# Attention's product A from fp16 halves of q and k, and a ring of four slots for the projected rows

**Profiler page.** How to read it: one execution, slowest core, us unless ns; L and a number is a source line. 1 busy time by engine, 2 the same in 40 slices (tenths; PEclk the granted TensorE clock), 3 DMA queues, 4 the chain that set the end, 5 groups by cost and what they waited for, 6 DMA issues and landing times.

```text
span 3158.7 us, 99269 instructions
## 1 busy us (share of the span) xinstructions
PE 3073.3 (97%) x35136; PEld 2703.4 (86%) x35136; DVE 2548.8 (81%) x4369; ACT 1690.9 (54%) x4296; POOL 1469.4 (47%) x2551
## 2 busy tenths in 40 slices
PE   5999999999999999899999999999999999999999
PEld 4888888888888888689889888988788888888888
DVE  7777777887777777477777777777899999999998
ACT  2777777777777777755555555555222222222222
POOL 4555555555555555244444444444444444444443
PEclk9999999999999999999999999999999999999999
DMA  3232332222333222444444444444211111111111
GB/s 86 93 107 106 106 106 104 101 102 105 106 106 106 106 106 103 139 135 148 152 145 151 144 151 146 151 146 131 63 56 55 55 55 55 55 55 55 55 55 46
DMA packets 238786, 319.88 MB, mean 101 GB/s; under 512 B 26996, under 2 KB 172788, under 8 KB 238712
## 3 DMA queue, kind: packets, MB, share of 16 engines
q1 hardware_dynamic: 238712, 318.88, 30.7%
HBM read 184.55 MB, written 134.22 MB: 101 GB/s over the span
## 4 chain that ended last, share of the span: by engine, by line
PE 94%; issue 2%; DVE 1%; ACT 1%; DVEq 0%; ACTq 0%
PE banks L473 36%; PE banks L756 21%; PE banks L1205 7%; PE banks L1176 5%; PE banks L768 4%; PE banks L1201 3%; PE banks L735 3%; PE banks L733 3%; PE banks L1241 3%; PE banks L273 3%; PE banks L1166 2%; PE banks L1302 1%; PE banks L1292 1%; PE banks L1255 1%; PE banks L1261 0%
## 5 line engine op out<-in xcount | busy, mean ns | idle before, releaser
L756 PE MATMUL banks<-ffn_xT_hl,w_hl 128*128 128x128 f16 x12288 | 731.5, 220 | 0.0
L473 PE MATMUL banks<-w_hl,midT_hl 128*128 128x256 f16 x6144 | 712.6, 273 | 5.4 <-DVE low_hl L656 4.8
L756 PEld LDWEIGHTS banks<-ffn_xT_hl,w_hl 128*128 128x128 f16 x12288 | 705.9, 98 | 1.8
L473 PEld LDWEIGHTS banks<-w_hl,midT_hl 128*128 128x128 f16 x6144 | 599.7, 98 | 76.4 <-DVE midT_hl L650 5.5
L629 DVE TENSOR_TENSOR_SCAN runmax<-restart,banks 128x1024 f32<-128x1024 f32 x256 | 585.4, 2287 | 9.9 <-PE banks L735 2.0
L252 POOL TENSOR_TENSOR ffn_var_eps<-ffn_moments,eps_col 128x1 f32<-128x1 f32 x256 | 48.5, 190 | 1038.8 <-DVE ffn_moments L248 1038.8
L650 DVE SCALAR_TENSOR_TENSOR midT_hl<-banks,midT_hl 128x1024 f16<-128x1024 f32 x256 | 312.7, 1221 | 226.2 <-ACT midT_hl L568 226.2
L568 ACT ACTIVATE midT_hl<-banks 128x1024 f16<-128x1024 f32 x256 | 261.4, 1021 | 255.9 <-PE banks L768 255.9
L634 DVE TENSOR_TENSOR step<-runmax 128x1024 bf16<-128x1024 f32 x256 | 314.4, 1228 | 8.9
L280 ACT ACTIVATE ffn_xT_hl<-banks 128x256 f16<-128x256 f32 x256 | 95.6, 374 | 403.9 <-PE banks L273 403.9
L473 PE MATMUL banks<-wqkfv_hl,att_xT_hl 128*128 128x512 f16 (+1 forms) x1536 | 293.1, 327 | 0.0
(11 more groups left out here) (140 smaller groups left out, 6558.8 us busy)
## 6 DMA issues: line engine op xcount, KB each, us to landing
projected<-qkvf_out SPq DMA_DIRECT2D x128, 384.0 KB, 2.4
qkv<-projected SPq DMA_DIRECT2D x128, 384.0 KB, 3.1
gates_d<-gates_out SPq DMA_DIRECT2D x128, 256.0 KB, 2.6
gates<-gates_d SPq DMA_DIRECT2D x128, 256.0 KB, 3.2
x_in<-in_L_attn_x SPq DMA_DIRECT2D x128, 128.0 KB, 2.1
x_res<-in_L_attn_x SPq DMA_DIRECT2D x128, 128.0 KB, 2.1
x<-x_out SPq DMA_DIRECT2D x128, 128.0 KB, 2.0
att_x_res<-x SPq DMA_DIRECT2D x128, 128.0 KB, 2.1
```

Source lines behind the costliest of these rows:

```text
L473: last = nc.tensor.matmul(dst, left(lp, k), right(rp, k), start=(k == 0 and lp == rp), stop=(k == blocks - 1 and lp == 1))
L756: nc.tensor.matmul(mid_ps[t.slot][:, cols], w1_hl[:, wp, k, cols], xT_hl[:, t.ring, xp, k], start=(c % PER_BANK == 0 and k == 0 and wp == xp),
```

**Timings so far.**

| | before |
|---|---|
| measured, median of three | 3160.51 us |
| the profiled execution's own time | 3160.54 us |
| its span in the profile | 3158.7 us |
| PE busy | 3073.3 us (97%) |
| DVE busy | 2548.8 us (81%) |
| ACT busy | 1690.9 us (54%) |
| POOL busy | 1469.4 us (47%) |

**Task.**

```python
def ffn(xf):                      # xf: layernormed tokens, 256 wide
    mask_logits = einsum('bl,lxy->bxy', xf @ m1, m2) + mb
    pick = argmax(mask_logits, axis=-1)
    mid = relu(einsum('ai,aji->aj', xf, w1p[j, pick]))
    return einsum('ai,aij->aj', mid, w2p[j, pick]) + b2

def attention(x):                 # 4 heads, K = V = M = 64
    q, k = swish(x @ Wq), swish(x @ Wk)
    v, f = x @ Wv, log_sigmoid(x @ Wf) / 8
    s = 1 - exp(f)
    # per token: hk = hk * exp(f) + k (x) s;  p = softmax(q * K**-0.5 @ hk)
    #            hv = hv * exp(f) + s (x) v;  o = p @ hv
    return (o * rsqrt(mean(o * o) + 1e-5) * g_norm_w) @ Wo

x = x + 0.5 * ffn(layernorm(x))
x = x + attention(layernorm(x))
x = x + 0.5 * ffn(layernorm(x))
```

**Modification.** k's turned tile is split into an fp16 high half (ScalarE's copy) and an fp16 low half (VectorE's subtraction, `k_low`), and q into halves in the first phase (ScalarE's `q_high`, GpSimd's `q_low`), stored as a fourth row beside q, k and v. Product A is then three fp16 matmuls per head in place of one of fp32. The loops of both products run over the head pairs outside and the two halves of the partitions inside; before it was the other way. ScalarE's copy of k and St is made in two parts. The buffer of projected rows has a ring of four slots with five rows each, and its semaphores are four.

```diff
-        qkvf_out = sb("qkvf_out", [P, 2, 4, d_model])
+        qkvf_out = sb("qkvf_out", [P, 4, 5, d_model])
...
                 def store_projected(t):
-                    after(sp, vf_scaled, t)
-                    after(sp, swish_made, t)
-                    sp.dma_start(projected[t.row], qkvf_out[:, t.slot, 0:3]).then_inc(qkvf_stored[t.slot], 16)
+                    after(sp, q_low_made, t)
+                    sp.dma_start(projected[t.row], qkvf_out[:, t.ring, 0:4]).then_inc(qkvf_stored[t.ring], 16)
...
-                              (store_projected, -6),
+                              (store_projected, -7),
...
+                def q_low(t):
+                    after(pool, q_high_made, t)
+                    q_hl = halves_of(qkvf_out[:, t.ring, 3:4])
+                    nc.gpsimd.tensor_tensor(q_hl[:, 1], qkvf_out[:, t.ring, 0], q_hl[:, 0], ALU.subtract
+                                            ).then_inc(q_low_made, 1)
...
+                def q_high(t):
+                    after(act, swish_made, t)
+                    nc.scalar.activation(halves_of(qkvf_out[:, t.ring, 3:4])[:, 0], qkvf_out[:, t.ring, 0], ACT.Copy
+                                         ).then_inc(q_high_made, 1)
...
                 def scale_vf(t):
                     after(act, vf_projected, t)
-                    after_dma(act, qkvf_stored, t, lag=2)
-                    after(act, S["gate_logsig"], t, lag=2)
+                    after_ring_dma(act, qkvf_stored, t, lag=4)
+                    after(act, S["gate_logsig"], t, lag=4)
...
-                              (swish, -5), (gate_softplus, -5), (gate_high, -6),
+                              (swish, -5), (q_high, -5), (gate_softplus, -5), (gate_high, -6),
...
-            qkv = fb("qkv", [P, 4, 3, D])
+            qkv = fb("qkv", [P, 4, 4, D])
...
-            kT_StT = fb("kT_StT", [P, 4, 2, PAIRS, P])
+            kT_hl = fb("kT_hl", [P, 2, 2, PAIRS, P], f16)
+            StT = fb("StT", [P, 4, PAIRS, P])
...
                 def evacuate_T(t):
                     after(act, S["T_done"], t)
                     after(act, S["B_done"], t, lag=4)
-                    nc.scalar.activation(kT_StT[:, t.ring],
-                                         bank_T[:, :].rearrange("p (n a t) -> p n a t", n=2, a=PAIRS),
-                                         ACT.Copy).then_inc(S["T_made"], 1)
+                    nc.scalar.activation(StT[:, t.ring], pairs_of(bank_T[:, D:2 * D]), ACT.Copy
+                                         ).then_inc(S["T_made"], 1)
+                    after(act, S["A_done"], t, lag=2)
+                    nc.scalar.activation(kT_hl[:, t.slot, 0], pairs_of(bank_T[:, 0:D]), ACT.Copy
+                                         ).then_inc(S["k_high_made"], 1)
...
+                def k_low(t):
+                    after(dve, S["k_high_made"], t)
+                    nc.vector.tensor_tensor(kT_hl[:, t.slot, 1], pairs_of(bank_T[:, 0:D]), kT_hl[:, t.slot, 0],
+                                            ALU.subtract).then_inc(S["k_low_made"], 1)
...
-                return Phase([(divide_o, -2), (decay_Hv, 0), (sum_squares, -2), (scale_logits, 0),
+                return Phase([(divide_o, -2), (decay_Hv, 0), (k_low, 1), (sum_squares, -2), (scale_logits, 0),
...
                     after(pe, S["T_made"], t, lag=1)
+                    after(pe, S["k_low_made"], t, lag=1)
...
-                def head_products(which, left, right, done):
-
-
-                    for z in range(2):
-                        rows = slice(z * HD, (z + 1) * HD)
-                        for a in range(PAIRS):
-                            last = nc.tensor.matmul(pair_ps[:, z, which, a * P:(a + 1) * P],
-                                                    left(rows, a), right(rows, a), start=True, stop=True)
-                    last.then_inc(done, 1)
-
                 def products_A(t):
...
-                    after(pe, S["T_made"], t)
+                    after(pe, S["k_low_made"], t)
 
                     after(pe, S["AB_masked"], t, lag=1)
-                    qT = pairs_of(qkv[:, t.ring, 0])
-                    head_products(0, lambda r, a: kT_StT[r, t.ring, 0, a], lambda r, a: qT[r, a], S["A_done"])
+                    qT = halves_of(qkv[:, t.ring, 3:4]).rearrange("p n (a t) -> p n a t", a=PAIRS)
+                    for a in range(PAIRS):
+                        for kp, qp in ((0, 0), (0, 1), (1, 0)):
+                            for z in range(2):
+                                rows = slice(z * HD, (z + 1) * HD)
+                                last = nc.tensor.matmul(pair_ps[:, z, 0, a * P:(a + 1) * P], kT_hl[rows, t.slot, kp, a],
+                                                        qT[rows, qp, a], start=(kp == qp), stop=(kp == 1))
+                    last.then_inc(S["A_done"], 1)
 
                 def products_B(t):
                     after(pe, S["PtT_made"], t)
 
                     pe.wait_ge(S["AB_masked"], t.n + 2)
-                    head_products(1, lambda r, a: kT_StT[r, t.ring, 1, a], lambda r, a: PtT[r, t.slot, a],
-                                  S["B_done"])
+                    for a in range(PAIRS):
+                        for z in range(2):
+                            rows = slice(z * HD, (z + 1) * HD)
+                            last = nc.tensor.matmul(pair_ps[:, z, 1, a * P:(a + 1) * P], StT[rows, t.ring, a],
+                                                    PtT[rows, t.slot, a], start=True, stop=True)
+                    last.then_inc(S["B_done"], 1)
```

More of the change, by code:

```diff
@@ L524, in finish_stores @@
                 def finish_stores():
+                    if in_first:
+                        for r in range(4):
+                            sp.wait_ge(qkvf_stored[r], 16 * tiles // 4)
                     for s in range(2):
                         if in_first:
-                            sp.wait_ge(qkvf_stored[s], 16 * tiles // 2)
                             sp.wait_ge(gates_stored[s], 16 * tiles // 2)
@@ L554, in gate_low @@
                                             ).then_inc(S["gate_low"], 1)
+                def q_low(t):
[3 more added lines that the diff above has]
+                                            ).then_inc(q_low_made, 1)
                 if in_first:
-                    stages += [(lambda t: norm2.centre(pool, t), -2), (gate_low, -7),
+                    stages += [(lambda t: norm2.centre(pool, t), -2), (q_low, -6), (gate_low, -7),
                                (first_only(make_attention_consts, pool), 0)]
@@ L580, in swish @@
                     after(act, qk_projected, t)
-                    nc.scalar.activation(qkvf_out[:, t.slot, 0:2], qkvf_ps[:, :].rearrange("p (n d) -> p n d", n=2),
+                    nc.scalar.activation(qkvf_out[:, t.ring, 0:2], qkvf_ps[:, :].rearrange("p (n d) -> p n d", n=2),
                                          ACT.Silu, scale=1.0 / S_ATT).then_inc(swish_made, 1)
                     nc.scalar.preload_act_table_set("natural_log_exp_and_others")
+                def q_high(t):
+                    after(act, swish_made, t)
+                    nc.scalar.activation(halves_of(qkvf_out[:, t.ring, 3:4])[:, 0], qkvf_out[:, t.ring, 0], ACT.Copy
+                                         ).then_inc(q_high_made, 1)
                 def gate_softplus(t):
                     after(act, vf_scaled, t)
-                    nc.scalar.activation(absgate[:, t.slot], qkvf_out[:, t.slot, 3], ACT.Abs
+                    nc.scalar.activation(absgate[:, t.slot], qkvf_out[:, t.ring, 4], ACT.Abs
                                          ).then_inc(S["gate_abs"], 1)
@@ L605, in scale_vf @@
                     after(act, vf_projected, t)
-                    after_dma(act, qkvf_stored, t, lag=2)
-                    after(act, S["gate_logsig"], t, lag=2)
-                    nc.scalar.activation(qkvf_out[:, t.slot, 2:4], qkvf_ps[:, :].rearrange("p (n d) -> p n d", n=2),
+                    after_ring_dma(act, qkvf_stored, t, lag=4)
+                    after(act, S["gate_logsig"], t, lag=4)
+                    nc.scalar.activation(qkvf_out[:, t.ring, 2:5:2], qkvf_ps[:, :].rearrange("p (n d) -> p n d", n=2),
                                          ACT.Copy, scale=1.0 / S_ATT).then_inc(vf_scaled, 1)
@@ L678, in gate_logsig @@
                     after(dve, S["gate_low"], t, lag=2)
-                    nc.vector.scalar_tensor_tensor(logsig[:, t.slot], qkvf_out[:, t.slot, 3], 0.0, lnone[:, t.slot],
+                    nc.vector.scalar_tensor_tensor(logsig[:, t.slot], qkvf_out[:, t.ring, 4], 0.0, lnone[:, t.slot],
                                                    ALU.min, ALU.subtract).then_inc(S["gate_logsig"], 1)
@@ L723, in mask_logits @@
                         pe.wait_ge(S["T_made"], tiles)
+                        pe.wait_ge(S["k_low_made"], tiles)
                         pe.wait_ge(S["state_sum_made"], tiles // CHUNKS * (CHUNKS - 1))
@@ L931, in begin @@
                 def begin():
```

(10 more changed lines are left out.)

**Forecast.** It took TensorE to bound attention: 51 us saved in 128 tiles, cut by 24 us of later starts of A and by a second chain through VectorE to about 20 us in all, giving 3141 us, range 3120 to 3166 us.

**Outcome.** Change in run time: -0.46%.

The changed kernel takes 3146.15 us (median of six runs, 3144.28 to 3149.11), the kernel before in the same comparison 3161.34 us. The ratio is 0.9954 with a 95% interval of 0.9944 to 0.9965: about 15 us faster, where 3141 us (3120 to 3166) was forecast.

What follows compares the result with a forecast made beforehand.

Steps and rivals of the forecast that it cites:

- TensorE bounds attention: In attention the kernel is bound by TensorE, where products A and B hold 1.19 us of each tile.
- The size of TensorE's gain, 0.40 us per tile: In attention, B falls to about 0.45 us and A to about 0.34 us, 51 us in 128 tiles.
- the half-array products overlapped in one of three steps: Products A and B before: 1.19 us against 1.78 us end to end; the new order pairs row halves everywhere.
- both halves of the gain add up: Products A and B: paired row halves and A's fp16 matmuls together save 0.40 us per tile.
- The later start of A in a first step, 0.45 us: First chunk: A waits some 1.3 us for two copies and a subtraction, against 0.84 us of logits; 0.45 us late.
- 0.1 us of the same in the other chunks: Other chunks, whose logits are longer: A starts about 0.1 us late.
- The term of 24 us for both: A's later starts in attention: 32 x 0.45 + 96 x 0.1 = 24 us given back.
- A second chain through VectorE's mask and St: Attention, transposes to St: VectorE gets 0.42 us more ahead of the mask, which cuts TensorE's gain.
- the forecast's 6.6 us for this chain: Attention, transposes to St: about 6.6 us per tile as a mean over the chunks, where a tile took 6.9 us.
- Nothing in the first feed-forward phase: ScalarE's 0.4 us and GpSimd's about 0.7 us more per tile of 9.4 us fit their idle time: no effect.
- the ring and the larger transfers lie behind the work: Buffer and transfers: the ring of four only loosens waits, and 128 KB more per store and load cost nothing.
- about 31 us given back: Attention: much of TensorE's 51 us comes back through A's later starts and the VectorE chain, leaving about 20 us.

**Why the prediction was nearly right in sum, and where its steps missed.**

The main cause: TensorE bounds attention, and its products A and B hold 0.94 us in an ordinary step where they held 1.19 us. Over a sequence of four tiles that is 4.78 us before (1.19 + 1.19 + 1.19 + 1.21) and 3.86 us after (1.01 + 0.94 + 0.94 + 0.97), 0.92 us less, 29 us in the 32 sequences. Of it 0.35 us per sequence, 11 us, goes back into a later start of A in each first step. What is left, 0.55 us per sequence, is 18 us; 15 us were measured. Of the two parts of the change the loop order is the one that pays: turned alone, with everything in fp32, it made the kernel take 3147.1 us against 3159.8 us. The fp16 halves alone, with the old order, gave 3162.9 us; on top of the order they brought 1 us by the medians and 3 us by the ratios (0.9954 against 0.9963), and the intervals of the two overlap: most of what they save on TensorE goes back into waits.

- **That TensorE bounds attention and the two products are where it gains: right.** Three of four steps became shorter by 0.22 to 0.25 us, where the products gave up 0.24 to 0.25 us.
- **The size of TensorE's gain, 0.40 us per tile: too large.** A was to take 0.34 us and B 0.45 us, 0.79 us together. They take 0.94 us: A 0.44 us and B 0.50 us. With B ahead of A, A took 0.34 us and B 0.65 us: whichever product comes first behind the full-array logits holds 0.10 to 0.15 us more, which the sum had left out. In the kernels before and after, the first half-array record starts 0.21 us after the last full-array one, and the next full-array one 0.20 us after B's last, where full-array records of these products follow each other in 0.11 us. The Trainium skill, "TensorEngine Tiling (Array Packing)", section Key Properties, says that different tiles of the array can load weights and multiply in parallel and that changing the tiling mode drains TensorE; the longer steps into and out of the half-array products agree with the second part, though no run here separates a drain from another cost of that place. Its first part agrees with the 0.34 us for 12 matmuls, 0.028 us each, where full-array ones of that width take 0.056 us.
- **That before, the half-array products overlapped in one of three steps, and the new order would pair the rest: wrong.** It was worked out from 1.19 us against 1.78 us end to end. But before, A's eight records already started in four pairs, 0.01 us apart, and of B's eight only two stood alone. Eight steps of 0.11 us are 0.88 us; the two single records add 0.1 us, the way in 0.1 us, and the second pair, which starts 0.20 us behind the first and not 0.11 us, another 0.1 us. So turning the loops alone took nothing from A (0.55 us to B's first record in both kernels) and 0.10 us from B.
- **That both halves of the gain add up: right on TensorE, not in the time.** In an ordinary step the order alone gave 0.10 us, the fp16 halves alone 0.12 us, both 0.25 us. In the kernel's time the order carried 12.75 us by itself, and the halves alone cost 3 us: their wait for k's low half (0.37 us per sequence) took nearly all that they saved (0.42 us), and the entry into attention became longer.
- **The later start of A in a first step, 0.45 us: right in kind, 0.35 us in size.** The logits that cover it there last 0.84 us, two copies and a subtraction with their hand-overs 1.19 us. With B issued ahead of A this gap was covered, and the kernel took 3136.2 us, 10 us less.
- **0.1 us of the same in the other chunks: wrong.** Their logits are longer, and A started as soon as they ended. The term of 24 us for both was 11 us.
- **A second chain through VectorE's mask and St that cuts the rest: wrong.** That row of work begins when B ends and moved forward with it: from the mask to the end of St it takes 3.76 us in both kernels, and St ended 0.05 us before the transposes began, where it had been 0.06 us. The 0.42 us of k's low half went into time in which VectorE had waited for ScalarE. With B first, a first step fell to 6.31 us, and the waits for St stayed as they were; the forecast's 6.6 us for this chain is as long as the mean step there (26.45 / 4 = 6.61 us), so no run here went below it.
- **Nothing in the first feed-forward phase: right for its pace.** Both kernels go at 10.00 us per tile (the forecast had 9.4 us, which is the spacing of the last tiles, where the phase runs out), and with q's halves and the ring of four alone the kernel took 3161.1 us against 3159.8 us.
- **That the ring and the larger transfers lie behind the work: wrong between the phases, as far as the profiles show, and a term that the sum left out.** Measured from the first phase's last block of 48 matmuls to the transposes of the twentieth tile of attention, less five sequences at each kernel's own pace, the kernel with q's halves and the ring alone took 6.4 us longer than the one before, the changed kernel 7.6 us, and those with the old order and with B first 7.1 and 6.1 us; with the loops turned alone, and no halves, it was 0.4 us. Each number is of one profile, but the four with halves agree against the two without. In that stretch (1310 to 1380 us) the granted clock was 0.80, 0.80, 0.80 and 0.83 of full speed with the halves and 0.88 in both kernels without; from 1320 to 1330 us the DMA engines were busy for 0.97 to 1.00 of the time against 0.70 and 0.75; and A waited 4.57 us for k's low half the first time, behind ScalarE's work for the phase that is ending, where it had waited 3.64 us for one copy. The lower of the clock's two levels is 1.2 GHz of 2.4; in the changed kernel it came after a stretch in which TensorE was busy for 3.70 of 10 us. No run separates these three, and the median of the kernel with the halves alone, 1.2 us above the one before, does not show the loss beyond its noise.
- **The other end of attention, not in the sum either.** Passing into the third phase (from the transposes of the hundredth tile to the ninth block of 48 matmuls there, less seven sequences), the changed kernel is 4.1 us faster than the one before, with a clock of 0.83 from 2220 to 2230 us against 0.66; this is not the change's, as the kernel with the loops turned alone gains the same 4.1 us there and the one with B first gains none. By the medians all four kernels with q's halves are slower than their pace in attention says, by 1 to 5.5 us, and the one with the loops turned alone is not.

The forecast of 3141 us came within 5 us of 3146 us by luck, because the errors leaned on each other: 51 us of gain in place of 29 us, and about 31 us given back in place of about 14 us.

**What to carry to other kernels.**

Products that use half of the array's rows should be issued so that neighbours use different halves; turning two loops is free and brought 12.75 us, where the whole rewrite brought 15 us. Try the free part alone first. Whether there is anything to pair, the start times of single records show before any change: one of the two products here was paired already. When operands get a longer way (a copy more, a subtraction more), look in each kind of step at what TensorE has to do meanwhile, and put independent work of it ahead of the product that waits: here product B, worth another 10 us. Where one phase hands over to the next, look at it by itself: the steady pace of both phases shows nothing of what is lost between them. A gain per instruction must be taken from where it stands in the stream: the first narrow product behind full ones costs more than the second.

**What the runs showed of the hardware.**

In the first phase GpSimd got one subtraction per tile more, and operations of both GpSimd and VectorE became longer that nobody had touched. The timeline of the changed kernel shows how; the two tiles differ only in which of the pair starts first.

```profile
607.03 1.24 DVE L647 TENSOR_TENSOR step<-runmax 128x1024 bf16<-128x1024 f32 x1
607.14 1.71 POOL L548 TENSOR_TENSOR x_res<-x_res,half_b 128x256 f32<-128x256 f32 x1
608.30 1.12 DVE L656 TENSOR_TENSOR unpicked<-step 128x1024 bf16<-128x1024 bf16 x1
...
616.89 0.73 POOL L548 TENSOR_TENSOR x_res<-x_res,half_b 128x256 f32<-128x256 f32 x1
617.04 1.67 DVE L647 TENSOR_TENSOR step<-runmax 128x1024 bf16<-128x1024 f32 x1
618.74 0.71 DVE L656 TENSOR_TENSOR unpicked<-step 128x1024 bf16<-128x1024 bf16 x1
```

Before, the addition on GpSimd had ended when these two of VectorE began (605.65 to 606.38 us, then 606.49 us), and all three had their short times: 0.73, 1.23 and 0.71 us. Behind GpSimd's new subtraction of 0.67 us it begins 0.7 to 0.95 us later against them and meets them, and whichever began first finishes in its time while the other waits for it: GpSimd 1.71 us, or VectorE 1.67 us. VectorE's operations that read PSUM (the scan L642, 2287 ns in both kernels) run beside GpSimd at no cost. The Trainium skill, "GPSIMD Engine Reference", section Key points, says that GpSimd shares its SBUF interfaces with VectorE, with contention when VectorE's instruction has two SBUF inputs or a 2-port mode; the trace agrees for two SBUF inputs (both of VectorE's operations here read two), and no run here shows the other case by itself. It cost no time: TensorE was busy for all of the 1000 us from 200 to 1200 us, in both kernels.
